# A sandwich layer with routed experts: another order and other places for the first expert's weights, the routing arithmetic and the scatter

### Which function is being tuned?

```python
x = x + _layernorm(attention(_layernorm(x)))        # linear attention, 16 heads, chunks of 128
x = x + _layernorm(ffn(_layernorm(x)))

def ffn(x):                                         # D = 1024, E = 12 experts
    def _geglu(h):
        a, g = jnp.split(h, 2, axis=-1)
        return a * jax.nn.gelu(g, approximate=False)
    xf = x.reshape(-1, D)
    ys = _geglu(xf @ Ws1 + bs1) @ Ws2 + bs2         # shared: Ws1 (1024, 4096), Ws2 (2048, 1024)
    logits = (xf @ Wr + br) / 1.5
    top_val, top_idx = jax.lax.top_k(logits, 2)
    top_w = jax.nn.softmax(top_val, axis=-1)
    ...
    act = _geglu(jnp.einsum('nd,edh->enh', xf, We1) + be1[:, None, :])   # We1 (12, 1024, 6144)
    yE = jnp.einsum('enh,ehd->end', act, We2) + be2[:, None, :]          # We2 (12, 3072, 1024)
    return ys + jnp.einsum('end,ne->nd', yE, w)     # w: the two weights of each token
```

### What was edited?

- Chunk c of an expert lies in place `PLACE[c]` of `wexp`. The buffers of the shared stage are laid out anew under these places: `ws1b` in places 8 to 23, `xs` in 24 to 27, an unused hole in 28 to 30, `ws2b` from 31 on, `xn2T` in 0 to 7 as before. `xb0`, `xT0` and the biases `bi` get addresses of their own.
- For the first block, chunks 0 to 2 are loaded once the routing indices are there and all scatters are issued, 3 to 6 when the scatters have landed, 7 to 22 one by one with the up units of the last shared quarter, 23 to 30 after its last up unit, 31 to 35 after its last down group. The up bias of the first block is loaded ahead of the chunks; the down bias after the stores.
- The prefix products of the router follow the fourth up unit; the second half of the router's VectorE chain is cut into seven parts, one after each of the up units 4 to 10.
- The pair of scatters of token tile n waits for a number of finished up units, from 12 (tile 0) to 42 (tile 15).
- The first rows `xb0` are loaded ahead of the stores of the last quarter, and TensorE waits for the end of those stores' sums only before the first block's down products. The loads of `ws2b` wait for all of attention's transposes and stores.

```diff
--- before.py
+++ after.py
@@ -30,6 +30,7 @@
 NB = (2 * T + E * (B - 1)) // B
 NCH = NRC + NRC // 2
 FAR = 1.0e6
+PLACE = [28, 29, 30, 24, 25, 26, 27] + list(range(8, 24)) + list(range(8)) + list(range(31, 36))
 
 CF_EPS = 0
 CF_EAT = 1
@@ -175,6 +176,9 @@
     mv = sb("mv", 8, F32)
     sd = sb("sd", 4, F32)
     rs = sb("rs", 4, F32)
+    bi = [sb(f"bi{i}", 2 * NRC, F32) for i in range(2)]
+    xb0 = sb("xb0", 2 * D, BF16)
+    xT0 = sb("xT0", NF * B, BF16)
     idb, ones, upper, mask4 = cb[:, 0:128], cb[:, 128:256], cb[:, 256:384], cb[:, 384:896]
     top = len(stack)
 
@@ -199,11 +203,12 @@
     release(low)
 
     ws1b = sb("ws1b", NSC * 2048, BF16)
+    xs = [sb(f"xs{i}", 4 * D, BF16) for i in range(2)]
+    sb("hole", 3 * 2048, BF16)
     ws2b = sb("ws2b", NSC * D, BF16)
     sact = sb("sact", NSC * 512, BF16)
     sga = sb("sga", 2 * 512, F32)
     ysh = sb("ysh", 2 * D, F32)
-    xs = [sb(f"xs{i}", 4 * D, BF16) for i in range(2)]
     ra = sb("ra", NT * E, F32)
     rb = sb("rb", NT * E, F32)
     oh1 = sb("oh1", NT * E, F32)
@@ -216,13 +221,12 @@
     release(top)
 
     wexp = sb("wexp", NCH * 2048, BF16)
-    xb = [sb(f"xb{i}", 2 * D, BF16) for i in range(2)]
-    xT = [sb(f"xT{i}", NF * B, BF16) for i in range(2)]
+    xb = [xb0, sb("xb1", 2 * D, BF16)]
+    xT = [xT0, sb("xT1", NF * B, BF16)]
     act = sb("act", NRC * B, BF16)
     ga = sb("ga", 3 * B, F32)
     yb = sb("yb", 2 * D, F32)
     b2 = [sb(f"b2_{i}", D, F32) for i in range(2)]
-    bi = [sb(f"bi{i}", 2 * NRC, F32) for i in range(2)]
     release(top)
 
     g1 = [sb(f"g1_{i}", D, F32) for i in range(2)]
@@ -361,16 +365,17 @@
                                  wrb[:, j * E:(j + 1) * E], start=(j == 0), stop=(j == NF - 1))
                 i.then_inc(s_rl, 1)
 
-        t.wait_ge(s_rt, 14)
-        t.matmul(bank[6][:, 0:NT * E], upper, mb[:, :], start=True, stop=False)
-        for j in range(NT - 1):
-            m = NT - 1 - j
-            t.matmul(bank[6][:, (j + 1) * E:NT * E].rearrange("p (a b) -> p a b", a=m), ones,
-                     mb[:, j * E:(j + 1) * E].unsqueeze(1).to_broadcast([128, m, E]),
-                     start=False, stop=(j == NT - 2))
-        for j in range(NT):
-            i = t.matmul(bank[7][:, 0:E], ones, mb[:, j * E:(j + 1) * E], start=(j == 0), stop=(j == NT - 1))
-        i.then_inc(s_pos, 1)
+        def prefix_counts():
+            t.wait_ge(s_rt, 14)
+            t.matmul(bank[6][:, 0:NT * E], upper, mb[:, :], start=True, stop=False)
+            for j in range(NT - 1):
+                m = NT - 1 - j
+                t.matmul(bank[6][:, (j + 1) * E:NT * E].rearrange("p (a b) -> p a b", a=m), ones,
+                         mb[:, j * E:(j + 1) * E].unsqueeze(1).to_broadcast([128, m, E]),
+                         start=False, stop=(j == NT - 2))
+            for j in range(NT):
+                i = t.matmul(bank[7][:, 0:E], ones, mb[:, j * E:(j + 1) * E], start=(j == 0), stop=(j == NT - 1))
+            i.then_inc(s_pos, 1)
 
         for q in range(NQ):
             for sc in range(NSC):
@@ -386,6 +391,8 @@
                                      xn2T[:, j * T + q * QT:j * T + (q + 1) * QT],
                                      start=(j == 0), stop=(j == NF - 1))
                 i.then_inc(s_sup, 1)
+                if u == 3:
+                    prefix_counts()
             t.wait_ge(s_sact, NSC * (q + 1))
             t.wait_ge(s_ws2, 16 * NSC // 2)
             for g in range(8):
@@ -398,8 +405,6 @@
                                  start=(sc == 0), stop=(sc == NSC - 1))
                 i.then_inc(s_sdn, 1)
 
-        t.wait_ge(s_ysh, 8 * NQ)
-
         def gather_T(s, tt):
             k = 2 * s + tt
             if tt == 0:
@@ -419,7 +424,7 @@
                     t.wait_ge(s_act, u - 2)
                 for ag in range(2):
                     for j in range(NF):
-                        c0 = c * 2048 + ag * 1024 + j * 128
+                        c0 = PLACE[c] * 2048 + ag * 1024 + j * 128
                         i = t.matmul(bank[u % 3][:, ag * B:(ag + 1) * B], wexp[:, c0:c0 + 128],
                                      xT[s % 2][:, j * B:(j + 1) * B],
                                      start=(j == 0), stop=(j == NF - 1))
@@ -430,13 +435,15 @@
                 gather_T(s + 1, 1)
             if s > 0:
                 t.wait_ge(s_ye, 4 * s)
+            else:
+                t.wait_ge(s_ysh, 8 * NQ)
             for sc in range(NRC):
                 if sc % 2 == 0:
                     t.wait_ge(s_wc[NRC + sc // 2], 16 * (s + 1))
                 t.wait_ge(s_act, NRC * s + sc + 1)
                 for tt in range(2):
                     for h in range(2):
-                        c0 = NRC * 2048 + sc * D + h * 512
+                        c0 = PLACE[NRC + sc // 2] * 2048 + sc % 2 * D + h * 512
                         i = t.matmul(bank[4 + 2 * tt + h][:, :], act[:, sc * B + tt * 128:sc * B + (tt + 1) * 128],
                                      wexp[:, c0:c0 + 512], start=(sc == 0), stop=(sc == NRC - 1))
                 if sc % 2 == 1:
@@ -504,11 +511,11 @@
             a.activation(xT[s % 2].ap().rearrange("p (j c) -> p j c", j=8)[:, :, tt * 128:(tt + 1) * 128],
                          bank16[3].rearrange("p (j c) -> p j c", j=8), AF.Copy).then_inc(s_xT, 1)
 
+        xT_ev(0, 0)
+        xT_ev(0, 1)
         a.wait_ge(s_sdn, 8 * NQ)
         a.wait_ge(s_yshst[0], 8 * NT)
         a.wait_ge(s_yshst[1], 8 * NT)
-        xT_ev(0, 0)
-        xT_ev(0, 1)
         for s in range(NB):
             a.wait_ge(s_bi[s % 2], 16 * (s // 2 + 1))
             for c in range(NRC):
@@ -666,63 +673,71 @@
         pre12 = rn[:, 0:E * E].rearrange("p (e k) -> p e k", e=E)
         cmpb = rn[:, 0:NB * E].rearrange("p (b e) -> p b e", b=NB)
         ebk, fw, same, again = (rp[:, i * NB:(i + 1) * NB] for i in range(4))
-        v.wait_ge(s_pos, 1)
-        v.tensor_tensor(cmp7, bank[7][:, 0:E].unsqueeze(2).to_broadcast([128, E, NTHR]),
...
-        v.tensor_copy(idxw[:, :], fw).then_inc(s_rt, 1)
+        def place_slots(part):
+            if part == 0:
+                v.wait_ge(s_pos, 1)
+                v.tensor_tensor(cmp7, bank[7][:, 0:E].unsqueeze(2).to_broadcast([128, E, NTHR]),
+                                cf[:, CF_THR:CF_THR + NTHR].unsqueeze(1).to_broadcast([128, E, NTHR]),
+                                ALU.is_gt).then_inc(s_rt, 1)
...
+                v.tensor_tensor(extra, extra, lone, ALU.mult).then_inc(s_sp, 1)
+            elif part == 1:
+                v.wait_ge(s_sp, 6)
+                v.tensor_tensor(more, more, extra, ALU.add).then_inc(s_sp, 1)
...
+            elif part == 2:
+                v.wait_ge(s_rt, 18)
+                v.tensor_tensor(start, start, cf[:, CF_IOE:CF_IOE + E], ALU.add).then_inc(s_rt, 1)
...
+            elif part == 3:
+                v.wait_ge(s_rt, 22)
+                v.tensor_tensor(rb3, oh23, ra3, ALU.mult).then_inc(s_rt, 1)
...
+                v.tensor_copy(slot1[:, :], m1).then_inc(s_rt, 1)
+                v.tensor_copy(slot2[:, :], m2).then_inc(s_rt, 1)
+            elif part == 4:
+                v.tensor_tensor(cmpb, cf[:, CF_BLK:CF_BLK + NB].unsqueeze(2).to_broadcast([128, NB, E]),
+                                start.unsqueeze(1).to_broadcast([128, NB, E]), ALU.is_ge).then_inc(s_rt, 1)
...
+            elif part == 5:
+                v.wait_ge(s_rt, 30)
+                v.tensor_scalar(idxb[:, :], fw, cf[:, CF_PID:CF_PID + 1], None, ALU.add, ALU.bypass).then_inc(s_rt, 1)
+                v.tensor_scalar(same, ebk, float(NCH * 128), float(-NCH * 128), ALU.mult, ALU.add).then_inc(s_rt, 1)
...
+            elif part == 6:
+                v.wait_ge(s_rt, 34)
+                v.scalar_tensor_tensor(fw[:, 1:NB], again[:, 1:NB], FAR, fw[:, 1:NB], ALU.mult, ALU.add).then_inc(s_rt, 1)
+                v.wait_ge(s_rt, 35)
+                v.tensor_copy(idxw[:, :], fw).then_inc(s_rt, 1)
 
         for q in range(NQ):
             for sc in range(NSC):
@@ -731,6 +746,8 @@
                 v.scalar_tensor_tensor(sact[:, sc * 512:(sc + 1) * 512], bank[2 * (u % 2)][:, :],
                                        cf[:, CF_BS1 + sc:CF_BS1 + sc + 1], sga[:, (u % 2) * 512:(u % 2) * 512 + 512],
                                        ALU.add, ALU.mult).then_inc(s_sact, 1)
+                if 4 <= u < 11:
+                    place_slots(u - 4)
             for g in range(8):
                 i4, h = g // 2, g % 2
                 n = 4 * q + i4
@@ -798,7 +815,8 @@
                 g.wait_ge(s_po, 8 * NQ)
             cast(ws1b[:, sc * 2048:(sc + 1) * 2048], ws1[sc], s_ws1)
         g.wait_ge(s_x1st, 16 * NQ)
-        g.wait_ge(s_xn2, NT)
+        g.wait_ge(s_xn2st, 16 * NQ)
+        g.wait_ge(s_ttr, 16 * NQ)
         for k in range(NSC // 2):
             cast(ws2b[:, k * 2048:(k + 1) * 2048], ws2[k], s_ws2)
 
@@ -808,44 +826,50 @@
             g.wait_ge(s_xs[q % 2], 16 * (q // 2 + 1))
             for i in range(4):
                 n = 4 * q + i
```

(110 more changed lines are left out.)

### What does the profiler show before the change?

How to read it: one execution, slowest core, us unless ns; L and a number is a source line. 1 busy time by engine, 2 the same in 40 slices (tenths; PEclk the granted TensorE clock), 3 DMA queues, 4 the chain that set the end, 5 groups by cost and what they waited for, 6 DMA issues and landing times.

```text
span 3205.5 us, 46654 instructions; the slowest of 8 cores (3108.0 to 3205.5 us)
## 1 busy us (share of the span) xinstructions
PE 2537.4 (79%) x17616; PEld 1678.0 (52%) x17616; DVE 840.5 (26%) x1640; ACT 560.5 (17%) x999; POOL 1097.7 (34%) x1136
## 2 busy tenths in 40 slices
PE   5666767559997199999999999977999998689700
PEld 2433333324443077676777767754777666466500
DVE  3445453422221022111222212211122112111266
ACT  2231313111110022111122211111122111111100
POOL 1000000030002255555555555543555555345011
PEclk9676868679999599999999999999999999999955
DMA  9420105370005929998998999999111189957776
GB/s 213 133 66 16 51 27 86 79 204 27 27 27 96 184 52 176 187 184 142 177 207 136 183 165 173 183 176 187 43 28 28 28 146 183 173 80 144 175 249 239
DMA packets 194678, 407.03 MB, mean 127 GB/s; under 512 B 89968, under 2 KB 90656, under 8 KB 194464
## 3 DMA queue, kind: packets, MB, share of 16 engines
q0 software_dynamic: 157792, 287.82, 52.3%
q1 hardware_dynamic: 36672, 116.24, 10.8%
HBM read 1137.20 MB, written 80.22 MB: 380 GB/s over the span
## 4 chain that ended last, share of the span: by engine, by line
PE 72%; another core or an unknown queue 9%; DVE 8%; DMA 4%; issue 4%; ACT 3%; DVEq 0%; SPq 0%; ACTq 0%; POOL 0%; POOLq 0%
PE b L423 33%; PE b L440 18%; PE b L385 6%; PE b L396 3%; PE b L244 2%; PE b L265 2%; PE b L345 2%; DVE t_st L538 2%; PE b L277 2%; DMA t_fx<-x1d 2%; PE b L310 1%; PE b L314 1%; DMA out<-t_fy 1%; ACT t_ga L519 1%
## 5 line engine op out<-in xcount | busy, mean ns | idle before, releaser
L839 POOL DMA_INDIRECT t_wexp<-we,t_idxw x972 | 961.4, 989 | 1171.7 <-PE b L423 467.1
L423 PE MATMUL b<-t_xT,t_wexp 128*128 128x256 bf16 x10368 | 1193.8, 277 | 159.9 <-DVE t_act L750 78.1
L423 PEld LDWEIGHTS b<-t_xT,t_wexp 128*128 128x128 bf16 x10368 | 1022.1, 99 | 327.6 <-issue 192.4
L440 PE MATMUL b<-t_wexp,t_act 128*128 128x512 bf16 x2592 | 568.0, 379 | 25.1 <-DMA t_wexp<-we,t_idxw 24.8
L750 DVE SCALAR_TENSOR_TENSOR t_act<-b,t_bi,t_ga 128x256 bf16<-128x256 f32 x648 | 308.3, 482 | 1043.4 <-ACT t_ga L519 993.1
L519 ACT ACTIVATE t_ga<-b,t_bi 128x256 f32<-128x256 f32 x648 | 301.5, 474 | 1581.2 <-PE b L423 1136.7
L440 PEld LDWEIGHTS b<-t_wexp,t_act 128*128 128x128 bf16 x2592 | 250.8, 98 | 330.7 <-issue 37.5
L385 PE MATMUL b<-t_xn2T,t_ws1b 128*128 128x512 bf16 x1024 | 228.5, 386 | 24.2 <-issue 15.7
L758 DVE TENSOR_TENSOR t_yb<-b,t_b 128x512 f32<-128x512 f32 x108 | 67.0, 683 | 570.0 <-PE b L440 489.4
L783 POOL DMA_DIRECT2D t_ws1b<-ws x16 | 8.5, 551 | 591.3 <-PE b L265 521.9
L385 PEld LDWEIGHTS b<-t_xn2T,t_ws1b 128*128 128x128 bf16 x1024 | 101.2, 99 | 150.5 <-issue 34.6
(11 more groups left out here) (123 smaller groups left out, 1177.5 us busy)
## 6 DMA issues: line engine op xcount, KB each, us to landing
yg<-t_yb SPq DMA_DIRECT2D x27, 1024.0 KB
t_wexp<-we,t_idxw POOLq DMA_INDIRECT x972
xg<-t_xn2T SPq DMA_DIRECT2D x27, 512.0 KB, 36.5
t_xb<-xg SPq DMA_DIRECT2D x27, 512.0 KB
t_xq<-x SPq DMA_DIRECT2D x4, 2048.0 KB, 17.1
t_watt<-wat POOLq DMA_DIRECT2D x16, 512.0 KB, 48.2
x1d<-t_xq SPq DMA_DIRECT2D x4, 2048.0 KB, 6.7
t_ws1b<-ws POOLq DMA_DIRECT2D x16, 512.0 KB, 8.8
```

Of the source, the lines that this page charges most:

```text
L423: i = t.matmul(bank[u % 3][:, ag * B:(ag + 1) * B], wexp[:, c0:c0 + 128], xT[s % 2][:, j * B:(j + 1) * B], start=(j == 0), stop=(j == NF - 1))
L440: i = t.matmul(bank[4 + 2 * tt + h][:, :], act[:, sc * B + tt * 128:sc * B + (tt + 1) * 128], wexp[:, c0:c0 + 512], start=(sc == 0), stop= ...
L839: g.indirect_dma_start(out=wexp[:, c * 2048:(c + 1) * 2048], out_offset=None, in_=we, in_offset=bass.IndirectOffsetOnAxis(ap=idxw[:, s:s + ...
```

### How fast was the old version?

| stretch of core 5 (us) | what runs | PE busy (us) | granted clock | DMA share | GB/s |
|---|---|---|---|---|---|
| 0 to 960 | attention, router, shared stage to its last quarter | 697.32 | 0.81 | 0.31 | 80 |
| 960 to 1020 | end of the shared stage | 53.09 | 0.97 | 0.39 | 62 |
| 1020 to 1080 | its last stores, first transposes | 21.01 | 0.69 | 1.03 | 192 |
| 1120 to 1220 | expert stage | 93.07 | 0.95 | 0.40 | 76 |
| 1220 to 1320 | expert stage | 94.18 | 1.00 | 1.04 | 175 |
| 1920 to 2800 | expert stage | 784.72 | 0.98 | 0.70 | 123 |
| 3100 to 3205 | sum of the parts and last norm | 0.00 | 0.50 | 0.70 | 245 |

### What was predicted before the run?

The prediction took the expert stage as bound by TensorE, with TensorE idle in two stretches ahead of it. Savings of 26 and 81 us, 107 less 4, gave 3219 - 103 = 3116 us, 8 times in 10 within 3093 to 3148.

### Did it help?

Change in run time: -3.5%.

The changed kernel took 3132.95 us as a median of ten runs (3085.29 to 3208.92), beside 3243.77 us for ten runs of the kernel before. The ratio is 0.9652, with an interval of 0.9585 to 0.9718: faster by 3.5%. (The medians include runs in which one half of the chip was slower; ratios leave these out, and where too few runs remain none is given.) The profiled execution took 3084.39 us, with a span of 3082.8 us on core 5, again the slowest: 122.7 us less than before.

A forecast was written before the change was run, and what follows sets the result against it.

The forecast's parts named there:

- the way into the expert stage: From the last shared down products to block 0's fourth unit: it starts near 1045 instead of 1126.0, 81 us saved.
- the router and the scatters: From the last router product to up unit 9: 36 us instead of 70, of which 26 us counted as saved.
- disturbed units: Shared up units running beside chunk loads are slowed; 4 us taken off the 107 us gain.
- the landing of the last store: Before block 0's first Gelu, which waits for it: last shared store put near 1043, down products starting at 996.0.
- The delay: During the last shared down groups: chunks 23 to 30 need 24 us and delay the stores by some 8 us.
- spread scatters that still disturb: In the shared up units after the router: paced scatters still disturb a little, so 26 us are counted as saved.
- the strongest way to a slower end: Shared up units: spread transfers disturb like the burst, 170 us lost against 91 saved, 3298 us; slower given 0.02.
- later blocks only shift: Expert blocks after block 0 only move earlier, so the 81 us saved at the entry are all on the path.

### Why was the prediction right, and where single steps missed?

The main cause of the gain is the way into the expert stage. Before, the first Gelu of block 0 waited 54 us for a small set of bias rows that stood in GpSimd's queue behind all 36 weight chunks of the first expert, and those chunks were released only when the last up unit of the shared stage was done. From the start of the last shared down products to the end of block 0 core 5 took 189.9 us before and 103.7 after. That is 86.2 us of the 122.7 by which the span fell. The second part is the stretch from the last router product to the start of those down products, 28.5 us. The forecast counted 103 us, 81 for the way into the expert stage and 26 for the router and the scatters, less 4 for disturbed units; these two stages gave 114.7. The main mechanisms held; three sizes were off, all to the cautious side: 81 came out as 86.2 by the end of block 0, 26 as 28.5, and the 4 were not needed. It put the time at 3116 us within 3093 to 3148; the runs gave a ratio of 0.9652, or 3107 us from 3219.

The entry, forecast at 81 us for the fourth unit of block 0, measured 89.0: that unit started 130.0 us after the first of the last down products before, and 41.0 after. The reason given, bias behind chunks with the DMA engines full, was tested: with the bias rows alone put ahead of the chunks in the kernel before, core 5's 189.9 us became 140.3 and 142.8 in two executions, and the kernel took 0.9875 of the time before. With the changed kernel's early chunks and the bias put back behind them it took 124.3 us and a ratio of 0.9757; with the bias first and the chunks released late, 143.1 us. The two parts are not additive (47 to 50 us for the bias order alone, 66 for the changed kernel without it, 86 together), because a row set behind 36 chunks waits for the length of the queue, and the early loads had emptied most of that queue. The forecast had not split them. A third part it did not name: block 0's first rows are now loaded ahead of the last stores, where before 13.47 us of the chain on core 5 went to that load after the last store. No run took this part out alone; with the early rows and the bias first but the chunks late, block 0 ended no sooner on core 5 than with the bias order alone (143.1 us beside 140.3 and 142.8). The Trainium skill, page "DMA: Bandwidth & Descriptors", section "Two DMAs through the same engine are not ordered", says that within one queue of a DMA engine descriptors start in order but are pipelined, so that an earlier one need not have finished writing when a later one completes. The start in order fits the trace of the kernel before: issued at 1068.4 us behind the chunks, the bias was used from 1124.8 on.

The term that was mis-sized there is the landing of the last store. It was reckoned that eight chunk loads beside the last down groups hold up the stores by some 8 us, and that the last store lands 47 us after those products begin. The first Gelu came after 39.8 us: 28.6 for the down groups and 11.2 for the last sum and the store. The delay itself was right. Issues of the stores on core 5 of the changed kernel, first in the quarters before the last (700 to 955 us), then in the last (960 to 1020 us):

```profile
yshd<-t_ysh SPq DMA_DIRECT2D x12, 512.0 KB, 2.7
...
yshd<-t_ysh SPq DMA_DIRECT2D x4, 512.0 KB, 9.8
```

(Count, size, median us from issue to landing; core 0 has 2.7 and 10.0.) Beside the chunk loads a store took some 7 us longer. But 27.8 for the down groups and 8 for the delay leave 11 of the 47 us, and the last sum and the delayed store together took just 11.2. The forecast does not say what its 11 us are; the numbers look as if the delay had been counted twice. What it did not foresee is a second effect of chunk loads issued in a row: before the change, beside 24 of them, the same down groups took 27.8 us on cores 0 to 3 but 42 to 48 on cores 4 to 7.

The router and the scatters, forecast at 36 us from the last router product to unit 9 of the shared stage, measured 35.7 (before: 70.2). The runs split the 34.4 us. With the router's arithmetic back in one piece, the stretch grows by 8.7 us on all cores alike. The rest, 25.7 us on core 5, is by subtraction that of the burst of scatters: with only their pacing undone, cores 0 to 3 lose nothing and cores 4 to 7 lose 20 to 49 us. Of the gain 5.9 us are given back before the shared stage ends (288.6 us from unit 9 to the last down products, before 282.7), chiefly in one stall of 8.3 us right after the bias and seven chunks were issued back to back. With the chunks released late instead, it was gone: from the first to the last shared down products cores 4 to 7 then took 255.1 us each, as cores 0 to 3 of the changed kernel do, where its cores 4 to 7 took 256.8 to 262.6. The net 28.5 us lie near the 26 that were counted (34 less 8 for spread scatters that still disturb), for a partly different reason: spread scatters cost nothing that the trace shows, a short burst of chunks did.

The 4 us set aside for up units beside chunk loads were not needed. In the last shared quarter, with 16 chunks landing and a DMA share of 0.88, sixteen units took 55.27 us, exactly the undisturbed time. That also settles the strongest way to a slower end, that spread transfers disturb as much as the burst did: one transfer for each unit of 3.45 us disturbed nothing. Within block 0 one stall of 6.0 us, again on ScalarE, remained on core 5.

That later blocks only shift held: after block 0 core 5 took 2019.6 us before and 2013.0 after.

What stays open is why a burst stops ScalarE, VectorE or TensorE on cores 4 to 7. The waits end with no event of the core that the profile shows. The Trainium skill, page "Runtime: NRT & Kernel Launch", section "Instruction fetch mechanics", says that each sequencer fetches its next instructions in 16 KiB blocks through a DMA queue of its own, and that this cost is mostly hidden. In the kernel before one of core 5's two instruction queues carried packets of 16 KB (149 packets, 2.44 MB), the other smaller ones of 8 KB (65 packets, 0.53 MB). In the burst of the kernel before, TensorE stood idle for 11.78 us on core 5 and went on at 701.77 us, and in the 1.4 us around that the DMA queues of that core carried the scatter and one instruction transfer:

```profile
q0 software_dynamic: 81, 0.25, 47.9%
q14 instruction: 1, 0.01, 4.2%
```

(Queue, kind: packets, MB, share; 700.5 to 701.9 us.) That would fit instructions that come late behind data, but the coincidence does not repeat. With the scatters in a burst in the changed kernel, ScalarE of core 5 stood still for 27.00 and 22.58 us from 699.7 us on, and in these 50 us the core's queues carried no instruction transfer:

```profile
q0 software_dynamic: 2800, 9.33, 65.1%
q1 hardware_dynamic: 1056, 2.10, 16.7%
```

Nor did they from 857 to 868 us in the changed kernel, around its stall of 8.3 us. So the traces do not bear this explanation out, and it would not say why cores 0 to 3 are spared. The cause of the stalls stays open.

### What carries over to other kernels?

Look in what order small operands stand in a queue with large ones: a row set needed by the first activation belongs ahead of the weights, and this one move gave 47 to 60 us of the entry by itself. Two repairs of one wait (shorten the queue, or leave its head early) overlap, so price them together. Issue prefetches at the pace at which the products run, one for each unit, as soon as any place is free: 16 chunks cost TensorE nothing so, while 32 scatters or 24 chunks in a row cost 8 to 49 us on cores 4 to 7; and read more than one core before blaming an engine.

### What did the hardware show that was not expected?

The same instructions with the same transfers behave differently on the two halves of the chip. In the kernel before, TensorE's timeline on core 0 shows up units 2 to 15 in one piece, the burst of scatters beside them:

```profile
664.89 48.51 PE L385 MATMUL b<-t_xn2T,t_ws1b 128*128 128x512 bf16 x219 [2.59 <-DVE t_sact L731]
```

and on core 5 the same work is broken up:

```profile
677.31 3.61 PE L385 MATMUL b<-t_xn2T,t_ws1b 128*128 128x512 bf16 x16 [0.17 <-issue]
684.69 5.30 PE L385 MATMUL b<-t_xn2T,t_ws1b 128*128 128x512 bf16 x16 [3.77 <-issue]
701.77 5.59 PE L385 MATMUL b<-t_xn2T,t_ws1b 128*128 128x512 bf16 x16 [11.78 <-issue]
```

The stretch from the last router product to the first shared down product took 70.5 us on cores 0 to 3 and 88.4, 97.8, 78.8 and 91.9 us on cores 4 to 7. The size of the loss changes from execution to execution: with only the bias moved, which leaves this stretch as it was, cores 0 to 3 took 70.5 us again in two executions and cores 4 to 7 took 82.5 to 112.6. As the metric is the slowest core, and that was core 5, the pacing of the scatters counts in full, although half of the chip gains nothing by it. The stalls cost clock as well. Over the 48 us from 664 us on the granted clock was 1.00 on core 0 and 0.82 on core 5. There it was still 1.00, the upper level of 2.4 GHz, up to 681 us, and 0.59 on average, near the lower level of 1.2 GHz, from 690 to 702 us, in which TensorE was busy for 0.23 us.
